# Graph attention and mixture of experts on one core: who builds the adjacency mask, and when the gate chain ends

## The chip, the core and the metric

The kernel runs on one core of a Trainium2 chip. The metric is the device time of one execution in microseconds. The engines are named as the profile names them: PE is TensorE, DVE is VectorE, ACT is ScalarE, POOL is GpSimd, SP is the engine that issues most transfers.

## What is computed

The reference takes 1354 nodes with 256 features each, and a 1354 x 1354 adjacency matrix of zeros and ones. A graph attention layer comes first, then a feed-forward layer with a shared branch and eight experts:

```python
e = leaky_relu(Wh1 + Wh2.T, 0.2)
mask = adj > 0
attention = softmax(where(mask, e, -1e12), axis=1)
negative_attention = -softmax(where(mask, -e, -1e12), axis=1)
h2 = concatenate([attention @ inp, negative_attention @ inp], axis=1) @ wtrans
x = x + elu(h2)
...
g_idx = argmax(flat @ group_gate_w.T + group_bias)      # 2 groups of 4 experts
topv, topi = top_k(softmax(e_sel), 2)                    # 2 experts of the group
out = swiglu(flat @ shared_in_w.T) @ shared_out_w.T + routed experts
x = x + out
```

## The kernel before

The queries go in tiles of 124 rows, eleven in all (tile 0 to tile 10). Every engine has its own program, written out by hand in order, and semaphores tie them together; so the order in which the code is written is the order on each engine. An opening part normalises the input, splits weights into pairs of half-precision tiles and computes tile 0's attention. `tile(1)` stands alone, tiles 2 to 9 are the steady part (in loops; DVE's last one is written out), then come `tile(T - 1)` and `last_tile()`. `tile(t)` interleaves two pieces of work: the attention of tile t, and the feed-forward layer of tile f = t - 1.

The work around the change, per tile:

- The mask. SP loads 124 rows of the adjacency matrix into `adj_sb` (float32, 1354 columns). `prepare_mask` (line 847, DVE) turns them into `madj` (bfloat16): 0 for an edge, -1e30 for none. It waits for the load and for `q_ready` of all three units of the tile before, since PE reads `madj` there.
- The maxima. `prepare_max(0)` and `prepare_max(1)` (line 855, DVE) each go over the 1354 columns of `madj` and `t_row` once. `prepare_shift` (lines 863 to 869) makes two small columns of `mcol` from them. PE transposes `mcol` (`mrow_part`, line 1182), ACT copies it to `mrow`, and PE needs it for the next tile's `shifts` (line 1191), which add mask and shift into PSUM (`q_ps`).
- The scores. Each tile has three units u = 0, 1, 2 of 4, 4 and 3 column blocks. `shifts(t, u)` on PE, `scores(t, u)` on DVE (line 888), `exps` and `highs` on ACT (lines 607, 612), `lows` on POOL (line 509), then `attend(t, u)` on PE (lines 1203 to 1208).
- The feed-forward layer of f. `hidden(f, w)` on PE (line 1244), w = 0 shared and w = 1 experts; `tanhs` on ACT (line 634); `swiglu` on DVE (lines 974, 978); `hid_high` on ACT (line 640); `hid_low` on POOL (line 518); then `shared_out` (lines 1261 to 1266) and `expert_pair(f, p)` (lines 1280 to 1284) on PE.
- The gate. `gate` on DVE picks the experts. Lines 951 to 954 compare and count, line 956 writes `cnt`, lines 960 to 965 make the weights `comb`. PE transposes `cnt` (`counts`, line 1250), ACT copies it to `cnt_t` (`cnt_copy`, line 648), and `shared_out` waits for that copy.
- The tail. `tail_start`, `tail_middle`, `tail_end` on DVE end the attention of tile t and write `y` (line 924), which PE transposes at the start of the next tile (`flat_transposes`, line 1216). `add_pair` (lines 1002, 1005) and `add_shared` (line 984) add up the output.

PE's order within a tile is: `shifts(t,0)`, `flat_transposes`, `expert_pair(f-1,3)`, `shifts(t,1)`, `gate_logits`, `hidden(f,0)`, `attend(t,0)`, `shifts(t,2)`, `hidden(f,1)`, `counts`, `attend(t,1)`, `shared_out`, `attend(t,2)`, `expert_pair(f,0)`, `mrow_part(t+1)`, `expert_pair(f,1)`, `expert_pair(f,2)`.

Of the kernel before, what the change touches and what calls it, by code (L numbers as in the profile page):

```python
# [19 lines left out]
P = 128  # L20
# [3 lines left out]
ALU = mybir.AluOpType  # L24
# [21 lines left out]
def gnn_moe_kernel(nc, x, adj, gat_w, gat_a, wtrans, ln_pair, sh_in, sh_out, sh_out_b,  # L46
# [32 lines left out]
    with ExitStack() as ctx:  # L79
# [55 lines left out]
        carrier = sb("carrier", [1, 1])  # L135

# [109 lines left out]
        madj_ready = sem("madj_ready")  # L246
        prep_chain = sem("prep_chain")
# [123 lines left out]
        def _(sp):  # L371
# [33 lines left out]
            for n in range(STAGES, len(weights)):  # L405
                load_weight(n)
                if n == STAGES + 1:
                    sp.wait_ge(madj_ready, 1)
                    for a, b in ROW_PARTS:
                        sp.dma_start(adj_sb[a:b, :], adj[R + a:R + b, :]).then_inc(adj_in, 16)  # L410
# [13 lines left out]
            sp.wait_ge(madj_ready, 2)  # L424
            for a, b in ROW_PARTS:
                sp.dma_start(adj_sb[a:b, :], adj[2 * R + a:2 * R + b, :]).then_inc(adj_in, 16)
            with sp.Fori(2, T - 2) as t:
                sp.wait_ge(madj_ready, t + 1)
                for a, b in ROW_PARTS:
                    sp.dma_start(adj_sb[a:b, :], adj[bass.ds((t + 1) * R + a, b - a), :]).then_inc(adj_in, 16)  # L430
                store(t - 2)
            sp.wait_ge(madj_ready, T - 1)
# [8 lines left out]
        def _(pool):  # L441
# [112 lines left out]
        def _(act):  # L554
            def weight_hi(n):
                src, hi, _ = weights[n]
                act.wait_ge(staged[n % STAGES], 16 * (n // STAGES + 1))
                nc.scalar.activation(flat_free(hi), stage[:, n % STAGES, :], ACT.Copy, scale=W_SCALE).then_inc(w_hi, 1)
# [25 lines left out]

            weight_hi(1)
# [78 lines left out]
            def tile(t, more):  # L664
# [12 lines left out]
                tanhs(f, 0)  # L677
                hid_high(f, 0)
# [40 lines left out]
            act.wait_ge(consts, 1)  # L719
# [25 lines left out]
        def _(dve):  # L745
# [95 lines left out]
            def prepare_mask(t, last=False):  # L841

                prep.tile(t)
                dve.wait_ge(adj_in, (t + 1) * 32)
                after(dve, q_ready, NU * t)
                r = LAST_R if last else R
                nc.vector.tensor_scalar(madj[0:r, 0:N], adj_sb[0:r, :], 0.0, -BIG, ALU.is_le, ALU.mult).then_inc(madj_ready, 1)  # L847
                dve.wait_ge(madj_ready, t + 1)
# [22 lines left out]

            def prepare(t, last=False):
                prepare_mask(t, last)
                prepare_max(0)
                prepare_max(1)
                prepare_shift(t)
# [59 lines left out]
            def gate(t):  # L936
# [16 lines left out]
                gates_c.link(nc.vector.tensor_reduce(picked[:, :], cmp_gt[:, :, :], AX_X, ALU.add))  # L953
                gates_c.link(nc.vector.tensor_scalar(picked[:, :], picked[:, :], 2.0, None, ALU.is_lt))  # L954
# [53 lines left out]
            def tile(t, more, last_next=False):  # L1008
# [14 lines left out]
                scores(t, 2)  # L1023
                if first:
                    weight_lo(11)
                    weight_lo(13)
                swiglu(f, 1)
                if more:
                    prepare(t + 1, last_next)
# [8 lines left out]
            def last_tile():  # L1038
# [6 lines left out]
                gate(f)  # L1045
                for n, p in enumerate(END_ORDER[1]):
                    add_pair(f, p, n)
# [11 lines left out]
            prepare_mask(0)  # L1059
# [28 lines left out]
            prepare_mask(1)  # L1088
# [14 lines left out]
            tile(T - 2, True, last_next=True)  # L1103
# [319 lines left out]
```

## Time and profile before

| | |
|---|---|
| time, median of 3 runs | 389.55 us (388.98 to 389.82) |
| the profiled execution: its time, its span | 389.92 us, 388.1 us |
| PE busy | 335.8 us, 87% of the span |
| DVE busy | 316.9 us, 82% |
| ACT busy | 181.6 us, 47% |
| POOL busy | 163.2 us, 42% |

The span is the time from the first to the last instruction of the trace. The rest of the time (1.8 us here) lies around it. Busy times are sums of instructions; a matmul counts until its result has left the array, so neighbours overlap, and an instruction that waits for a port of the memory while it runs counts as busy too.

### The profile page before, as it was taken

To read this page: it belongs to the slowest core of one execution; us is meant where nothing else is said; L and a number is where in the kernel's file an instruction comes from. 1 tells how busy PE (TensorE), PEld (TensorE's weight loads), DVE (VectorE), ACT (ScalarE), POOL (GpSimd) and SP (SyncE) were. 2 spreads that over 40 slices of the span, in tenths; PEclk is the share of its full clock that TensorE was granted. 3 is DMA by queue.
4 is the path that set the end of the run, shared out by engine and by line. 5 is a ranking of instruction groups with operands and counts; after the bars stand their busy time and mean duration, and the time that the engine had idled before them with its cause. 6 is when DMAs were issued, how large, how long until landed. Compare 5 with 4: busy or idle time off the path is not lost.

```text
span 388.1 us, 8185 instructions
## 1 busy us (share of the span) xinstructions
PE 335.8 (87%) x2940; PEld 232.6 (60%) x2940; DVE 316.9 (82%) x772; ACT 181.6 (47%) x373; POOL 163.2 (42%) x141
## 2 busy tenths in 40 slices
PE   1686793798699998998998999998999999999997
PEld 0452362386268477477477478477478478488473
DVE  4889979889987987987987987987987987985564
ACT  2677483655154453453453454363364365263120
POOL 7299649155534234234234234244244244143120
PEclk9989699689899999999999999999999999999999
DMA  8989200140100200200200200200200200000000
GB/s 235 328 178 301 96 0 0 27 154 11 59 15 2 69 14 0 69 13 0 69 13 0 69 13 0 69 13 0 69 13 0 64 13 0 0 15 3 0 15 14
DMA packets 10367, 19.63 MB, mean 51 GB/s; under 512 B 1969, under 2 KB 7329, under 8 KB 10350
## 3 DMA queue, kind: packets, MB, share of 16 engines
q1 hardware_dynamic: 10344, 19.40, 17.3%
q8 instruction: 10, 0.16, 0.2%
q14 instruction: 7, 0.06, 0.0%
q10 hardware_dynamic: 6, 0.01, 0.0%
HBM read 18.01 MB, written 1.39 MB: 50 GB/s over the span
## 4 chain that ended last, share of the span: by engine, by line
DVE 44%; issue 23%; PE 21%; ACT 6%; DMA 3%; POOL 1%; SPq 1%; DVEq 1%; ACTq 0%
DVE work L888 6%; PE psum L1284 4%; PE psum L1281 4%; PE psum L1280 4%; DVE gact L974 3%; DVE madj L847 3%; DVE acc_o L1002 3%; PE psum L1244 3%; DVE cmp_gt L952 2%; DVE picked L954 2%; ACT work L607 2%; ACT work L612 2%; DMA stage<-ex_out 2%; DVE stat L865 2%; DMA work<-gat_a 1%
## 5 line engine op out<-in xcount | busy, mean ns | idle before, releaser
L509 POOL TENSOR_TENSOR work<-work 128x992 f16<-128x992 f32 (+3 forms) x33 | 64.7, 1962 | 44.2 <-ACT work L612 44.2
L1280 PE MATMUL psum<-ew,h_hi 128*128 128x512 f16 x176 | 67.6, 384 | 1.3 <-ACT h_hi L640 1.2
L1281 PE MATMUL psum<-ew,h_hi 128*128 128x512 f16 x176 | 67.7, 384 | 0.0
L1244 PE MATMUL psum<-flat_hi,in_hi 128*128 128x124 f16 (+1 forms) x352 | 59.2, 219 | 1.1 <-POOL flat_lo L513 1.1
L1244 PE MATMUL psum<-flat_lo,in_hi 128*128 128x124 f16 (+1 forms) x352 | 59.2, 219 | 0.0
L1244 PE MATMUL psum<-flat_hi,in_lo 128*128 128x124 f16 (+1 forms) x352 | 59.2, 219 | 0.0
L518 POOL TENSOR_TENSOR h_lo<-hid,h_hi 128x496 f16<-128x496 f32 (+1 forms) x22 | 36.2, 1645 | 53.4 <-ACT h_hi L640 53.4
L1203 PE MATMUL psum<-v_hi,work 128*128 128x257 f16 x242 | 54.8, 273 | 0.0
L1204 PE MATMUL psum<-v_lo,work 128*128 128x256 f16 x242 | 54.8, 273 | 0.0
L855 DVE CUSTOM_DVE_ANT_0 ttr_out<-madj,t_row 128x1354 bf16<-128x1354 bf16 x22 | 45.3, 2061 | 0.9
L1284 PE MATMUL psum<-ew,h_lo 128*128 128x512 f16 x176 | 45.2, 379 | 0.0
L888 DVE TENSOR_TENSOR work<-psum,ramp 128x496 f32<-128x496 f32 (+3 forms) x66 | 38.1, 619 | 2.4 <-issue 1.3
L640 ACT ACTIVATE h_hi<-hid 128x496 f16<-128x496 f32 (+1 forms) x22 | 13.5, 614 | 55.7 <-DVE hid L978 55.7
L607 ACT ACTIVATE work<-work 128x992 f32<-128x992 f32 (+3 forms) x33 | 31.5, 955 | 16.1 <-DVE work L888 15.9
L493 POOL TENSOR_TENSOR mv<-mv,neg_half 128x1 f32<-128x1 f32 x11 | 6.1, 554 | 73.7 <-DVE mv L918 73.7
L602 ACT ACTIVATE ramp<-s_row,t_ramp 128x124 f32 (+1 forms) x121 | 36.2, 383 | 1.7 <-DVE t_ramp L824 1.7
L1244 PEld LDWEIGHTS psum<-flat_hi,in_hi 128*128 128x128 f16 x352 | 35.6, 101 | 1.4 <-POOL flat_lo L513 1.2
L1244 PEld LDWEIGHTS psum<-flat_lo,in_hi 128*128 128x128 f16 x352 | 34.8, 99 | 0.2
L1244 PEld LDWEIGHTS psum<-flat_hi,in_lo 128*128 128x128 f16 x352 | 34.9, 99 | 0.0
L974 DVE SCALAR_TENSOR_TENSOR gact<-gact,psum 128x496 f32<-128x496 f32 (+1 forms) x22 | 14.6, 664 | 23.5 <-ACT gact L634 23.5
L1002 DVE SCALAR_TENSOR_TENSOR acc_o<-psum,comb,acc_o 128x256 f32<-128x256 f32 x43 | 20.7, 482 | 15.5 <-PE psum L1284 14.4
L612 ACT ACTIVATE work<-work 128x992 f16<-128x992 f32 (+3 forms) x33 | 31.5, 955 | 3.0
(184 smaller groups left out, 696.6 us busy)
## 6 DMA issues: line engine op xcount, KB each, us to landing
adj_sb<-adj SPq DMA_DIRECT2D x11, 592.4 KB
stage<-ex_out SPq DMA_DIRECT2D x8, 512.0 KB, 5.9
out<-acc_o SPq DMA_DIRECT2D x11, 112.0 KB
xall<-x SPq DMA_DIRECT2D x1, 1120.0 KB
xall<-x SPq DMA_DIRECT2D x2, 512.0 KB, 4.5
stage<-sh_in SPq DMA_DIRECT2D x2, 512.0 KB, 10.4
stage<-ex_in SPq DMA_DIRECT2D x2, 512.0 KB, 12.1
adj_sb<-adj SPq DMA_DIRECT2D x10, 63.5 KB
```

What stands on the lines that cost most here:

```text
L509: nc.gpsimd.tensor_tensor(scored(p_lo[:, u], t, u), scored(prob[:, u % 2], t, u), scored(p_hi[:, u], t, u), ALU.subtract).then_inc(plo_don ...
L518: nc.gpsimd.tensor_tensor(h_lo[:, w, :, 0:r], by_chunk(hid, r), h_hi[:, w, :, 0:r], ALU.subtract).then_inc(hlo_done[w], 1)
L607: nc.scalar.activation(pr, pr, ACT.Exp).then_inc(exp_done, 1)
L612: nc.scalar.activation(scored(p_hi[:, u], t, u), scored(prob[:, u % 2], t, u), ACT.Copy).then_inc(phi_done, 1)
L855: prep.link(nc.vector.tensor_tensor_reduce(out=ttr_out[:, :], in0=madj[:, 0:N], in1=t_row[:, 0:N], scale=1.0, scalar=-2 * BIG, op0=(ALU.ad ...
L888: nc.vector.tensor_tensor(o3, q3, ramp[:, j0:j0 + n, 0:rows(t)], ALU.subtract if s else ALU.add).then_inc(z_done, 1)
L1203: mm(acc_ps[s][:, 0:VW], lhsT=p_hi[:, u, s, i], rhs=v_hi[:, j0 + j, s, 0:VW], start=(j0 + j == 0), stop=False)
L1204: mm(acc_ps[s][:, 0:C], lhsT=p_hi[:, u, s, i], rhs=v_lo[:, j0 + j, s, :], start=False, stop=False)
L1244: ins = mm(bank[:, c * P:c * P + rows(t)], lhsT=a[:, w, k, cols], rhs=b[:, k, 0:rows(t)], start=(n == 0), stop=(n == len(terms) - 1))
L1280: mm(bank, lhsT=h_hi[:, 1, k, :], rhs=ew[:, 0, k, cols], start=(k == 0), stop=False)
L1281: mm(bank, lhsT=h_hi[:, 1, k, :], rhs=ew[:, 1, k, cols], start=False, stop=False)
L1284: ins = mm(bank, lhsT=h_lo[:, 1, k, :], rhs=ew[:, 0, k, cols], start=False, stop=(k == KH - 1))
```

## The change

ACT makes the mask in two passes, `Sign` and then scale and bias (`madj = sign * 1e30 - 1e30`), and DVE no longer does. ACT does it in `mask(t + 1)` between `tanhs(f, 0)` and `hid_high(f, 0)`; for tile 0 ahead of its first weight in the opening, and for tile 1 behind `highs(0, 2)`. SP may load the next rows as soon as the first pass has read `adj_sb` (`madj_sign`). On DVE the gate chain is cut in two: `gate` ends with line 953, and the rest (`gate_end`) comes behind `scores(t, 2)`. `prepare_max(0)` moves ahead of `swiglu(f, 1)`; `prepare_max(1)` and `prepare_shift` stay behind it.

```diff
+        minus_big = sb("minus_big", [P, 1])
...
+            def mask(t):
+
+                act.wait_ge(adj_in, (t + 1) * 32)
+                after(act, q_ready, NU * t)
+                nc.scalar.activation(madj[0:R, 0:N], adj_sb[0:R, :], ACT.Sign).then_inc(madj_sign, 1)
+                act.wait_ge(madj_sign, t + 1)
+                nc.scalar.activation(madj[0:R, 0:N], madj[0:R, 0:N], ACT.Identity, bias=minus_big[0:R, :], scale=BIG).then_inc(madj_ready, 1)
+
...
+            act.wait_ge(consts, 1)
+            mask(0)
             weight_hi(1)
             act.wait_ge(inp_h, T)
...
                 exps(0, 2)
                 highs(0, 2)
+                mask(1)
                 weight_hi(6)
...
                 route_exp(f)
                 tanhs(f, 0)
+                if more:
+                    mask(t + 1)
                 hid_high(f, 0)
...
-            def prepare_mask(t, last=False):
+            def prepare_start(t):
 
                 prep.tile(t)
-                dve.wait_ge(adj_in, (t + 1) * 32)
-                after(dve, q_ready, NU * t)
-                r = LAST_R if last else R
-                nc.vector.tensor_scalar(madj[0:r, 0:N], adj_sb[0:r, :], 0.0, -BIG, ALU.is_le, ALU.mult).then_inc(madj_ready, 1)
                 dve.wait_ge(madj_ready, t + 1)
...
                 gates_c.link(nc.vector.tensor_reduce(picked[:, :], cmp_gt[:, :, :], AX_X, ALU.add))
+
+            def gate_end(t):
+
                 gates_c.link(nc.vector.tensor_scalar(picked[:, :], picked[:, :], 2.0, None, ALU.is_lt))
...
                 swiglu(f, 0)
                 scores(t, 2)
+                gate_end(f)
...
+                if more:
+                    prepare_start(t + 1)
+                    prepare_max(0)
                 swiglu(f, 1)
                 if more:
-                    prepare(t + 1, last_next)
+                    prepare_max(1)
+                    prepare_shift(t + 1)
                 add_shared(f)
```

Apart from that SP waits for `madj_sign` in place of `madj_ready`, POOL sets `minus_big` once, and the compiled program of either kernel holds a single table load of ACT, at its start. PE's order is unchanged.

The first place is ACT's program within the steady loop, from the small exponential of the gate (`e`) on. Before:

```order
L644 ACTIVATE e,route<-z,route 128x8
L634 ACTIVATE gact<-psum 128x4x124
L640 ACTIVATE h_hi<-hid 128x4x124
L605 ISA
L607 ACTIVATE work<-work 128x2x3x124
L294 REGISTER_ALU
L612 ACTIVATE work<-work 128x2x3x124
L634 ACTIVATE gact<-psum 128x4x124
L648 ACTIVATE cnt_t<-psum 128x128
```

And of the changed kernel, the same stretch:

```order
L657 ACTIVATE e,route<-z,route 128x8
L647 ACTIVATE gact<-psum 128x4x124
L560 ISA
L296 REGISTER_ALU
L562 ACTIVATE madj<-adj_sb 124x1354
L564 ACTIVATE madj<-madj,minus_big 124x1354
L653 ACTIVATE h_hi<-hid 128x4x124
L618 ISA
L620 ACTIVATE work<-work 128x2x3x124
L296 REGISTER_ALU
L625 ACTIVATE work<-work 128x2x3x124
L647 ACTIVATE gact<-psum 128x4x124
```

The two passes over 1354 columns now stand between the first `tanhs` and the first `hid_high`; `exps`, `highs`, the second `tanhs` and `cnt_copy` follow behind them.

The second place is DVE's program in tile 9 (the last tile that prepares another, written out), from the gate's count (`picked`) to the first maximum. Before:

```order
L953 TENSOR_REDUCE picked<-cmp_gt 128x8
L954 TENSOR_SCALAR picked<-picked 128x8
L956 TENSOR_SCALAR cnt<-picked 128x2x8
...
L965 TENSOR_SCALAR comb<-comb,route 128x8
L974 SCALAR_TENSOR_TENSOR gact<-gact,psum 128x4x124
L978 SCALAR_TENSOR_TENSOR hid<-psum,gact 128x4x124
L888 TENSOR_TENSOR work<-psum,ramp 128x3x124 x2
L974 SCALAR_TENSOR_TENSOR gact<-gact,psum 128x4x124
L978 SCALAR_TENSOR_TENSOR hid<-psum,gact 128x4x124
L847 TENSOR_SCALAR madj<-adj_sb 114x1354
L298 MEMSET carrier 1x1
L855 ISA ttr_out,stat<-madj,t_row 128x1354
```

And of the changed kernel:

```order
L958 TENSOR_REDUCE picked<-cmp_gt 128x8
L982 SCALAR_TENSOR_TENSOR gact<-gact,psum 128x4x124
L986 SCALAR_TENSOR_TENSOR hid<-psum,gact 128x4x124
L893 TENSOR_TENSOR work<-psum,ramp 128x3x124 x2
L962 TENSOR_SCALAR picked<-picked 128x8
L964 TENSOR_SCALAR cnt<-picked 128x2x8
...
L973 TENSOR_SCALAR comb<-comb,route 128x8
L300 MEMSET carrier 1x1
L866 ISA ttr_out,stat<-madj,t_row 128x1354
L866 ISA stat 128x1
L982 SCALAR_TENSOR_TENSOR gact<-gact,psum 128x4x124
L986 SCALAR_TENSOR_TENSOR hid<-psum,gact 128x4x124
```

The end of the gate and the first maximum now fill the place between `scores(t, 2)` and the second `swiglu`; the mask is gone from DVE.

## Rows read from the trace of the kernel before

**Rows 1.** Busy time of each engine in stretches of the loop (us): PE, PEld, DVE, ACT, POOL.
```profile
186.41:215.45 29.04, 26.86 (x244) 19.25 (x243) 24.27 (x64) 13.60 (x30) 10.69 (x8) 1.00 0.10 28
215.45:244.06 28.61, 26.84 (x244) 19.25 (x243) 23.84 (x63) 13.60 (x30) 10.76 (x8) 1.00 0.10 28
...
sum 201.98, PE 187.93 PEld 134.69 DVE 168.42 ACT 95.17 POOL 74.89; mean PE 26.85 PEld 19.24 DVE 24.06 ACT 13.60 POOL 10.70
```

**Rows 2.** Waits of the whole run: who waits for whom: us, times, longest.
```profile
PE psum L1182 <- DVE mcol L869: 17.5, 11, 6.3
```

**Rows 3.** PE in order of time, one period: start, duration, idle before.
```profile
196.02 0.43 PE L1216 MATMUL psum<-ident_f,tail_sb 128*128 128x128 f32 x2 [0.21 <-DVE tail_sb L924]
...
204.90 0.48 PE L1191 MATMUL psum<-mrow,madj 128*128 128x248 f16 x3
...
208.51 0.22 PE L1250 MATMUL psum<-ident_h,cnt 128*128 128x128 f16 x1 [0.53 <-DVE hid L978]
...
211.84 0.27 PE L1261 MATMUL psum<-so_hi,h_hi 128*128 128x256 f16 x1 [0.48 <-ACT cnt_t L648]
...
218.95 0.28 PE L1182 MATMUL psum<-ident_h,mcol 128*128 128x128 f16 x2 [0.96 <-DVE mcol L869]
```

**Rows 4.** ACT in order of time, the same period.
```profile
203.64 0.56 ACT L634 ACTIVATE gact<-psum 128x496 f32<-128x496 f32 x1
208.40 0.62 ACT L640 ACTIVATE h_hi<-hid 128x496 f16<-128x496 f32 x1 [4.20 <-DVE hid L978]
209.30 0.82 ACT L607 ACTIVATE work<-work 128x744 f32<-128x744 f32 x1 [0.29 <-DVE work L888]
210.24 0.82 ACT L612 ACTIVATE work<-work 128x744 f16<-128x744 f32 x1
210.97 0.56 ACT L634 ACTIVATE gact<-psum 128x496 f32<-128x496 f32 x1
211.43 0.27 ACT L648 ACTIVATE cnt_t<-psum 128x128 f16<-128x128 f16 x1
```

**Rows 5.** Groups of ACT's instructions: count, busy us, mean ns of one.
```profile
L590 ACT ACTIVATE t_row<-psum 128x1354 f32<-128x1354 f32 x1 | 1.3, 1282 | 0.0
...
L563 ACT ACT_TABLE_LOAD x1 | 1.3, 1283 | 0.8 <-PEq L1414 0.8
```

**Rows 6.** DVE in order of time, the same period.
```profile
203.54 2.14 DVE L952 TENSOR_TENSOR cmp_gt<-cmp_gt,cmp_eq 128x64 f32<-128x64 f32 x1
...
208.28 0.99 DVE L888 TENSOR_TENSOR work<-psum,ramp 128x372 f32<-128x372 f32 x2
211.56 0.67 DVE L974 SCALAR_TENSOR_TENSOR gact<-gact,psum 128x496 f32<-128x496 f32 x1 [2.30 <-ACT gact L634]
...
212.86 0.86 DVE L847 TENSOR_SCALAR madj<-adj_sb 124x1354 bf16<-124x1354 f32 x1
213.76 1.57 DVE L855 CUSTOM_DVE_ANT_0 ttr_out<-madj,t_row 128x1354 bf16<-128x1354 bf16 x1
...
215.38 2.36 DVE L855 CUSTOM_DVE_ANT_0 ttr_out<-madj,t_row 128x1354 bf16<-128x1354 bf16 x1
```

**Rows 7.** POOL in order of time, the same period.
```profile
203.53 2.07 POOL L509 TENSOR_TENSOR work<-work 128x992 f16<-128x992 f32 x1 [0.90 <-ACT work L612]
209.09 1.13 POOL L518 TENSOR_TENSOR h_lo<-hid,h_hi 128x496 f16<-128x496 f32 x1 [3.49 <-ACT h_hi L640]
...
213.75 2.56 POOL L518 TENSOR_TENSOR h_lo<-hid,h_hi 128x496 f16<-128x496 f32 x1 [1.02 <-ACT h_hi L640]
```

**Rows 8.** ACT's copy of the score row `t_row` in the opening, in order of time.
```profile
26.92 1.28 ACT L590 ACTIVATE t_row<-psum 128x1354 f32<-128x1354 f32 x1
```

**Rows 9.** DVE in the opening: the first maximum.
```profile
29.94 2.39 DVE L855 CUSTOM_DVE_ANT_0 ttr_out<-madj,t_row 128x1354 bf16<-128x1354 bf16 x1
```

**Rows 10.** PE's waits in the opening and in tile 1, in order of time.
```profile
41.07 1.33 PE L1358 MATMUL psum<-ident_b,t_parts 128*3 128x128 bf16 x11 [5.43 <-DVE t_parts L833]
...
103.47 0.28 PE L1182 MATMUL psum<-ident_h,mcol 128*128 128x128 f16 x2 [3.11 <-DVE mcol L869]
```

More of the change, by code:

```diff
@@ L246, in gnn_moe_kernel @@
         madj_ready = sem("madj_ready")
+        madj_sign = sem("madj_sign")
         prep_chain = sem("prep_chain")
@@ L407, in _ @@
                 if n == STAGES + 1:
-                    sp.wait_ge(madj_ready, 1)
+                    sp.wait_ge(madj_sign, 1)
                     for a, b in ROW_PARTS:
@@ L422, in store @@
                         sp.dma_start(dst, acc_o[a:b, :]).then_inc(out_stored, 16)
-            sp.wait_ge(madj_ready, 2)
+            sp.wait_ge(madj_sign, 2)
             for a, b in ROW_PARTS:
@@ L427, in _ @@
             with sp.Fori(2, T - 2) as t:
-                sp.wait_ge(madj_ready, t + 1)
+                sp.wait_ge(madj_sign, t + 1)
                 for a, b in ROW_PARTS:
@@ L431, in _ @@
                 store(t - 2)
-            sp.wait_ge(madj_ready, T - 1)
+            sp.wait_ge(madj_sign, T - 1)
             for a, b in LAST_PARTS:
@@ L456, in _ @@
                                         pattern=[[-1, P]], channel_multiplier=1)
+            nc.gpsimd.memset(minus_big[:, :], -BIG)
             nc.gpsimd.memset(madj[:, :], 1.0)
@@ L718, in _ @@
             nc.scalar.activation(t_rows[:, :], t_rows_ps[0:3, 0:NP], ACT.Copy).then_inc(t_rows_done, 1)
-            act.wait_ge(consts, 1)
             act.wait_ge(t_rows_done, 1)
@@ L870, in prepare_shift @@
                 prep.done()
[L872 to L876, printed above, removed]
             def scores(t, u):
@@ L1006, in add_pair, with tile @@
                                                in1=acc_o[:, :], op0=ALU.mult, op1=ALU.add).then_inc(pair_used, 1)
-            def tile(t, more, last_next=False):
+            def tile(t, more):
                 f = t - 1
@@ L1045, in last_tile @@
                 gate(f)
+                gate_end(f)
                 for n, p in enumerate(END_ORDER[1]):
@@ L1057, in v_low @@
                                                op0=ALU.mult, op1=ALU.subtract).then_inc(vl_done, 1)
-            prepare_mask(0)
+            prepare_start(0)
             weight_lo(1)
@@ L1087, in _ @@
             v_low(T - 1)
-            prepare_mask(1)
+            prepare_start(1)
             prepare_max(0)
@@ L1102, in _ @@
                 tile(t, True)
-            tile(T - 2, True, last_next=True)
+            tile(T - 2, True)
             tile(T - 1, False)
```

## The prediction

> **What bounds the kernel now.** I read the busy times by stretch first, because most of the run is one period repeated: seven periods of the loop take 201.98 us, 28.85 us each, and PE is busy for 187.93 us of them [rows 1]. That leaves PE 14.05 us idle, 2.0 us a period. Two kinds of period alternate, one of 29.04 us and one of 28.61 us; PE's work is the same in both (26.86 and 26.84 us), so only the idle time differs, 2.18 against 1.77 us. DVE is busy for 24.06 us a period. So PE is close to its floor of 26.86 us, and a change can win at most what PE waits for, 2.0 us in each of the eight tiles 2 to 9.
>
> Next, which waits are these. The list of waits puts the shift column first (`mcol`, 17.5 us over the run, most of it in the opening tiles) [rows 2]. In the period from 186.41 PE waits four times: 0.21 us for `y`, 0.53 us ahead of `counts`, 0.48 us ahead of `shared_out`, 0.96 us for `mcol` [rows 3]; together the 2.18 us. All but the third end with DVE, and that one with ACT, whose second `tanhs` and `cnt_copy` come behind a late `hid_high` and a late `scores(t,2)` [rows 4]. So DVE's order sets all of PE's waits. DVE is not short of time, though: it stands idle for 2.30 us ahead of the second `swiglu` [rows 6] and does mask, both maxima and shift only then.
>
> A third thing is in the rows of DVE and POOL together. The comparison of line 952 has 64 elements and takes 2.14 us; it starts at 203.54 us, when POOL has just begun `lows(t,1)` (203.53 us, 2.07 us), and both end together [rows 6, 7]. POOL's `hid_low` takes 2.56 us in place of 1.13 when the first maximum runs beside it, and then the second maximum takes 2.36 us in place of 1.57 [rows 6, 7]. The two engines exclude each other for whole instructions.
>
> **The change, term by term.** *DVE* loses the mask, 0.86 us a tile [rows 6]. The first maximum, 1.57 us, and the gate's end, about 1.1 us, move into the 2.30 us ahead of the second `swiglu`. The gate's end no longer stands before the first `swiglu` and `scores(t,2)`. What DVE has left behind the second `swiglu` is one maximum and the shift, so `mcol` is ready some 2.5 to 3 us earlier than 218.9 us.
>
> *ACT* gains two passes over 1354 columns, which the trace doesn't show. The nearest row of that width takes 1.28 us [rows 5]; two and a handover of 0.12 us (210.12 to 210.24 in [rows 4]) are 2.68 us, the low end. Scaling 0.82 us for 744 columns in full gives 1.49 us each, 3.10 us in all, the high end. I take the middle, 2.9 us. The pair can't start before PE's `shifts(t,2)` has ended, 204.90 + 0.48 us, plus about 0.07 us: 205.45 us. The first `tanhs` has ended by then (203.64 + 0.56 us). The mask ends at 208.35 us. Queued behind it are `hid_high`, `exps`, `highs`, `tanhs` and `cnt_copy`, and PE waits for the last. Instructions of ACT that don't depend on each other overlap by 0.09 us (210.24 + 0.82 against 210.97 us), so `hid_high` starts at 208.26, `exps` at 208.79 (0.62 less 0.09), `highs` at 209.73 (0.94 on, as from 209.30 to 210.24), `tanhs` at 210.46 (0.73 on), `cnt_copy` at 210.92 (0.46 on), and PE's `shared_out` at 211.33 us (0.41 on, as from 211.43 to 211.84) [rows 3, 4]. Without any wait PE would be there at 211.84 - 0.53 - 0.48 = 210.83 us. So one wait of 0.50 us stays on this path: ACT is now what PE waits for, but less than before. The ends of the mask's price make it 0.28 and 0.70 us.
>
> The Trainium skill ("ScalarE: Activation LUTs", Rules for kernel authors) advises VectorE over ScalarE for such arithmetic, which speaks against this change; the 0.86 us against some 2.9 us bears it out, but the choice here is by who has the time. From the cost formula on that page (section What ACT_TABLE_LOAD costs), 1.31 and 1.41 us for the passes, an estimate by it would be 2.84 us with the handover and a wait of 0.44 us.
>
> *The other waits.* With 1.37 us of `swiglu` and 0.99 us of scores ahead of it, `cnt` could be late for `counts`. It isn't, if the gate itself is earlier, and I expect that: `y` is no longer late, so `scores(t,0)` moves up by about 0.7 us against PE, POOL starts `lows(t,0)` and ends it as much earlier, the gate's blocked `z` operation gets through earlier, and line 952 comes before `lows(t,1)` rather than with it. Then `cnt` is ready near 206.7 us, against 207.98 us, when PE gets to `counts`. For `mcol`: the second maximum can start when POOL's `lows(t,2)` ends, about 212.5 us; then POOL takes the ports for `hid_low` (1.13 us, [rows 7]), and the small operations of the shift come behind it. That gives `mcol` near 216.1 us, against PE's `mrow_part` near 217.2 us: 1.1 us to spare. `y` follows with about the same margin. If the cover of 1.1 us goes, each us beyond it costs 1 us a tile.
>
> The sum for eight tiles: 8 x (2.0 - 0.5) = 12.0 us won.
>
> *The opening.* ACT makes tile 0's mask ahead of a weight, two row sums and `t_row`, so `t_row` starts 2.7 to 2.9 us later than 26.92 us [rows 8]. DVE's first maximum waited until 29.94 us because of its own mask and a weight [rows 9]; it now waits for `t_row`, which ends near 31.0 us. That is 1.1 us late, before the exclusion by POOL's weight splitting, whose instructions of 1 to 2 us can round it up to 2.2 us or down to 0.4 us. PE waits 5.43 us for what DVE makes next (`t_parts`) [rows 10], so the delay goes through. I take 1.0 us lost. Tile 1's mask lies under POOL's `lows` of tile 0, which held DVE's anyhow: nothing. In tile 1 the first maximum pushes the second `swiglu` back by some 3 us, so PE waits some 3 us more ahead of `expert_pair(0,0)`, and the wait of 3.11 us for `mcol` goes [rows 10]; they cancel to within 1 us. Tile 10 and the last tile have no mask, and PE has no wait there that DVE's gate ends: nothing. Earlier loads by SP change nothing, since none is waited for.
>
> Together -12.0 + 1.0 = -11.0 us. The profiled execution took 389.92 us, 0.37 us above the median of 389.55 us. So 378.9 us against it and about 378.6 us against the median.
>
> **The rivals.** *PE's waits only move in part.* If line 952 keeps meeting `lows(t,1)`, the gate ends 2 us later, `cnt` is ready at about 208.5 us, and `shared_out` starts near 211.53 us: a wait of 0.70 us, 1.3 us won a tile, 380.2 us in all. For it speaks that the tie was 10 ns in the rows shown; against it that `scores(t,0)` moves up.
>
> *DVE stays the bound.* The Trainium skill ("SBUF — State Buffer", Who interferes with whom) says that the engine that starts first keeps the shared ports for its whole instruction, even against a DVE operation with two inputs there. As a mechanism of this kernel: if the shift's small operations or a maximum are caught once more than I have counted, by 1.1 to 2.1 us, the margin of 1.1 us is gone and PE waits up to 1 us more a tile. Then little more than the mask's 0.86 us is won: 8 x 0.86 - 1.0 = 5.9 us, 383.7 us. The rows of 2.56 and 2.36 us show that it happens once a tile already.
>
> *Slower: ACT's pair is much dearer than a plain copy.* The place is the same chain behind `tanhs`; each us more is a us more of PE's wait. With 1.0 us lost in the opening, it decides where PE's wait reaches 1.9 us, that is a pair of 4.3 us. Two table loads of 1.28 us each [rows 5] per mask would do it: 2.9 + 2.6 = 5.5 us, a wait of 3.1 us, 8 x 1.1 + 1.0 + 2.6 = 12.4 us lost, 402.0 us. Against it stands that the compiled program has one load only, and no row of ACT with over 1000 columns costs over 1.5 us.
>
> *The opening costs much more.* ACT is 2.8 us late there, and if all of it and another block of 2.1 us reach PE, 4.9 us are lost in place of 1.0: 382.5 us.
>
> **How the numbers follow.** The forecast case, 376 to 380 us, has 0.5; the partial one 0.2; DVE as the bound 0.14; a dear opening 0.08; slower 0.05; nothing gained, by several of these, 0.03. The price of the mask moves the forecast by 1.6 us either way and the opening by 1.2 us, so its lower end is about 375.5 us. The range 375.0 to 384.0 us leaves out the slow case and the ends. A measurement of this kernel tells about 0.2% (0.8 us) from no change: faster 0.93, same 0.02, slower 0.05.
>
> **What would show it.** The period of the loop at 27.4 us; ACT's two passes at 1.3 and 1.4 us; PE waiting for `cnt_t` by 0.4 to 0.6 us, and no longer for `mcol` and `y` in tiles 2 to 9; line 952 (957 now) at 0.2 us; POOL's second `hid_low` behind the second maximum; PE's first wait for `t_parts` 0.4 to 2.2 us later. It is wrong if PE still waits for `mcol` in the loop, if the passes take over 3.1 us together, or if the opening shifts by over 3 us.

## The result, and the profile after

The changed kernel takes 374.46 us, the median of 4 runs (373.70 to 375.38), against 389.62 us for the kernel before on the same chip. The ratio is 0.9614, with a 95% interval from 0.9589 to 0.964: 3.9% faster. The forecast was 378.6 us; the measured time lies 0.5 us below the low end of its range. The profiled execution took 375.38 us with a span of 373.5 us, 14.6 us less span than before.

The busy times of the loop come first. The first row stands for six equal periods (tiles 3 to 8), the second is that of tile 9, and the sum is over all seven (columns as in [rows 1]):

```profile
163.34:190.27 26.93, 26.31 (x245) 19.43 (x244) 24.01 (x61) 16.13 (x31) 10.64 (x7) 1.00 0.10 30
...
298.00:324.78 26.78, 26.30 (x244) 19.34 (x243) 21.18 (x61) 16.02 (x31) 10.63 (x7) 1.00 0.02 5
sum 188.37, PE 184.18 PEld 135.90 DVE 165.18 ACT 112.80 POOL 74.42; mean PE 26.31 PEld 19.41 DVE 23.60 ACT 16.11 POOL 10.63
```

The period is 26.93 us in tiles 3 to 8; it was 29.04 or 28.61. Look at PE's own column: it does the same work as before and is busy for 26.31 us, not for the 26.85 us of [rows 1]. The floor under the forecast has moved, and that turns out to be the main finding.

PE's waits in the stretch from 136 to 298 us (six periods) are one line now:

```profile
PE psum L1264 <- DVE cnt L964: 3.7, 6, 0.6
```

And PE in order of time around it; the rows of line 1258 are the last two matmuls of `hidden(f,1)`, line 1264 is `counts`, line 1275 `shared_out`:

```profile
202.33 0.22 PE L1258 MATMUL psum<-flat_lo,in_hi 128*128 128x124 f16 x1
202.38 0.22 PE L1258 MATMUL psum<-flat_hi,in_lo 128*128 128x124 f16 x1
203.23 0.23 PE L1264 MATMUL psum<-ident_h,cnt 128*128 128x128 f16 x1 [0.62 <-DVE cnt L964]
...
205.93 0.27 PE L1275 MATMUL psum<-so_hi,h_hi 128*128 128x256 f16 x1
```

Of the four waits of [rows 3], those for `y`, `cnt_t` and `mcol` are gone; the one ahead of `counts` has grown from 0.53 to 0.62 us. ACT in the same period:

```profile
200.04 1.33 ACT L562 ACTIVATE madj<-adj_sb 124x1354 bf16<-124x1354 f32 x1 [1.21 <-PE psum L1205]
201.41 1.43 ACT L564 ACTIVATE madj<-madj,minus_big 124x1354 bf16<-124x1354 bf16 x1
202.74 0.60 ACT L653 ACTIVATE h_hi<-hid 128x496 f16<-128x496 f32 x1
203.24 0.81 ACT L620 ACTIVATE work<-work 128x744 f32<-128x744 f32 x1
204.16 0.82 ACT L625 ACTIVATE work<-work 128x744 f16<-128x744 f32 x1
204.89 0.57 ACT L647 ACTIVATE gact<-psum 128x496 f32<-128x496 f32 x1
205.35 0.27 ACT L661 ACTIVATE cnt_t<-psum 128x128 f16<-128x128 f16 x1
```

The pair takes 2.80 us from start to end, and `cnt_t` is there about 0.17 us before PE gets to `shared_out` (205.76 against 205.93 us; 205.76 is the start of the copy and 0.41 us, the distance from copy to `shared_out` in [rows 3, 4]). DVE and POOL, the answer to [rows 6, 7]:

```profile
198.22 2.09 DVE L957 TENSOR_TENSOR cmp_gt<-cmp_gt,cmp_eq 128x64 f32<-128x64 f32 x1
...
202.99 0.18 DVE L964 TENSOR_SCALAR cnt<-picked 128x16 f16<-128x16 f32 x1
...
207.40 1.56 DVE L866 CUSTOM_DVE_ANT_0 ttr_out<-madj,t_row 128x1354 bf16<-128x1354 bf16 x1
...
209.12 0.85 DVE L874 TENSOR_TENSOR stat<-stat,st_col 128x1 f32<-128x1 f32 x1
...
210.64 0.17 DVE L880 TENSOR_SCALAR mcol<-stat 128x2 f16<-128x2 f32 x1
```

```profile
198.15 2.08 POOL L512 TENSOR_TENSOR work<-work 128x992 f16<-128x992 f32 x1 [0.84 <-ACT work L625]
203.41 1.13 POOL L521 TENSOR_TENSOR h_lo<-hid,h_hi 128x496 f16<-128x496 f32 x1 [3.18 <-ACT h_hi L653]
...
208.28 1.67 POOL L521 TENSOR_TENSOR h_lo<-hid,h_hi 128x496 f16<-128x496 f32 x1 [0.77 <-ACT h_hi L653]
```

Here line 957 (952 before) still starts together with `lows(t,1)`, 0.07 us behind it, and still takes 2.1 us. `cnt`, behind it and behind the first `swiglu` and `scores(t,2)`, is ready at 203.17 us, and PE's `counts` follows at once. `mcol` is ready at 210.81 us, 1.1 us before PE's `mrow_part` at 211.91 us.

It is so in tiles 3 to 8. In tile 2 and in tile 9 line 957 is ahead of `lows(t,1)`, and PE waits at another place. Tile 9:

```profile
305.66 0.22 DVE L957 TENSOR_TENSOR cmp_gt<-cmp_gt,cmp_eq 128x64 f32<-128x64 f32 x1
...
313.51 0.27 PE L1275 MATMUL psum<-so_hi,h_hi 128*128 128x256 f16 x1 [0.48 <-ACT cnt_t L661]
```

Line 957 takes 0.22 us (0.23 in tile 2), `counts` isn't waited for, and PE waits 0.48 us ahead of `shared_out` (0.47 in tile 2).

In the opening, ACT's `t_row` and PE's first wait for DVE (the answer to [rows 8, 10]):

```profile
29.64 1.28 ACT L603 ACTIVATE t_row<-psum 128x1354 f32<-128x1354 f32 x1
```

```profile
42.20 1.33 PE L1372 MATMUL psum<-ident_b,t_parts 128*3 128x128 bf16 x11 [5.88 <-DVE t_parts L848]
```

`t_row` is 2.72 us later and PE 1.13 us. The starts of `shifts(t,0)` split the 14.6 us of span: at tile 0 the changed kernel is 1.05 us behind (49.46 against 48.41 us), at tile 1 0.56 us, at tile 2 0.07 us (108.18 against 108.11 us). Tiles 2 to 9 take 216.60 us instead of 230.78: 14.18 us won. The rest, tile 10 and the last tile, takes 48.72 instead of 49.21 us. These are starts of one execution of each kernel; the runs of the changed kernel lie 1.7 us apart.

### The profile page after: what moved, and what is told of

Read it like the earlier page. It is cut to its first block, busy times and chain, and to the rows that moved or that the text cites. A ratio compares the mean times of both kernels' runs of the same rounds, so it can differ in the third digit from the quotient of the medians.

```text
span 373.5 us, 8223 instructions
## 1 busy us (share of the span) xinstructions
PE 331.6 (89%) x2940; PEld 234.7 (63%) x2940; DVE 303.6 (81%) x761; ACT 209.0 (56%) x395; POOL 158.9 (43%) x142
## 4 chain that ended last, share of the span: by engine, by line
PE 54%; DVE 23%; issue 11%; ACT 6%; DMA 4%; POOL 1%; SPq 1%; DVEq 0%; ACTq 0%
PE psum L1298 10%; PE psum L1294 9%; PE psum L1295 9%; DVE work L893 5%; PE psum L1258 4%; PE psum L1222 4%; PE psum L1217 4%; PE psum L1218 4%; DVE cmp_gt L957 3%; DMA stage<-ex_out 2%; PE psum L1205 2%; DMA work<-gat_a 2%; PE psum L1188 2%; DVE gact L982 1%; PE psum L1275 1%
## 5 line engine op out<-in xcount | busy, mean ns | idle before, releaser
L512 POOL TENSOR_TENSOR work<-work 128x992 f16<-128x992 f32 (+3 forms) x33 | 68.7, 2084 | 42.0 <-ACT work L625 42.0
L1217 PE MATMUL psum<-v_hi,work 128*128 128x257 f16 x242 | 54.8, 273 | 0.0
L521 POOL TENSOR_TENSOR h_lo<-hid,h_hi 128x496 f16<-128x496 f32 (+1 forms) x22 | 31.4, 1429 | 52.4 <-ACT h_hi L653 52.4
L866 DVE CUSTOM_DVE_ANT_0 ttr_out<-madj,t_row 128x1354 bf16<-128x1354 bf16 x22 | 37.3, 1694 | 6.3 <-issue 6.3
L640 ACT ACTIVATE flat<-psum,lnsb 128x128 f32<-128x128 f32 x22 | 8.9, 454 | 48.9 <-PE psum L1230 48.9
L1222 PE MATMUL psum<-v_hi,work 128*128 128x257 f16 x242 | 32.0, 272 | 0.0
```

The lines of the kernel that those rows point to most:

```text
L512: nc.gpsimd.tensor_tensor(scored(p_lo[:, u], t, u), scored(prob[:, u % 2], t, u), scored(p_hi[:, u], t, u), ALU.subtract).then_inc(plo_don ...
L866: prep.link(nc.vector.tensor_tensor_reduce(out=ttr_out[:, :], in0=madj[:, 0:N], in1=t_row[:, 0:N], scale=1.0, scalar=-2 * BIG, op0=(ALU.ad ...
L1217: mm(acc_ps[s][:, 0:VW], lhsT=p_hi[:, u, s, i], rhs=v_hi[:, j0 + j, s, 0:VW], start=(j0 + j == 0), stop=False)
L1222: ins = mm(acc_ps[s][:, 0:VW], lhsT=p_lo[:, u, s, j * P:(j + 1) * P], rhs=v_hi[:, j0 + j, s, 0:VW], start=False, stop=(j0 + j == T - 1))
```

## The experiments

Nine kernels were run, in the order in which they stand here. Two questions led them: which part of the change brings what, and why the loop gained 14.2 us where 12.0 were forecast. Each ratio is against the kernel before on the same chip, with its 95% interval. In the diffs, ... marks what is left out.

**Only the order of DVE.** The mask stays on DVE, directly ahead of the first maximum (in `prepare_start`), and goes from ACT, for tiles 0 and 1 too; SP waits for `madj_ready` again. All the rest is the changed kernel.

```diff
-                if more:
-                    mask(t + 1)
...
+                nc.vector.tensor_scalar(madj[0:r, 0:N], adj_sb[0:r, :], 0.0, -BIG, ALU.is_le, ALU.mult).then_inc(madj_ready, 1)
```

> This kernel has DVE's new order (end of the gate behind the scores of unit 2, first maximum ahead of the second swiglu) and SP's and ACT's old program: DVE makes the mask, directly ahead of the first maximum. Theory A (the order won the time, the mask's move little): DVE's margin of about 1 us ahead of mrow_part pays for the 0.86 us of the mask, so the period of the loop stays at 26.9 to 27.3 us and the kernel takes 373 to 378 us. Theory B (each us taken off DVE is a us won): 8 x 0.86 = 6.9 us of the gain of 15 us go, 381 us.

Measured: 385.0 us (382.6 to 386.34), ratio 0.9851 (0.9794 to 0.9908). Both theories were too fast, by 7 and by 4 us. Two periods of the loop, and line 949 there (957 in the changed kernel) with POOL's `lows(t,1)` at the same moment, first in a long period, then in a short one:

```profile
166.59:195.55 28.96, 26.73 (x245) 19.16 (x244) 26.49 (x63) 13.48 (x29) 9.79 (x8) 1.00 0.09 28
195.55:222.83 27.28, 26.58 (x244) 19.14 (x243) 24.55 (x63) 13.47 (x29) 9.87 (x7) 1.00 0.10 29
```

```profile
174.92 2.13 DVE L949 TENSOR_TENSOR cmp_gt<-cmp_gt,cmp_eq 128x64 f32<-128x64 f32 x1
...
203.85 0.23 DVE L949 TENSOR_TENSOR cmp_gt<-cmp_gt,cmp_eq 128x64 f32<-128x64 f32 x1
```

```profile
174.90 2.07 POOL L512 TENSOR_TENSOR work<-work 128x992 f16<-128x992 f32 x1 [0.89 <-ACT work L615]
...
203.85 2.17 POOL L512 TENSOR_TENSOR work<-work 128x992 f16<-128x992 f32 x1 [0.91 <-ACT work L615]
```

POOL first by 20 ns: DVE takes 2.13 us for 64 elements. No difference in the printed start: DVE takes 0.23 us and POOL 0.10 us more. The period differs by 1.68 us. In all four long periods line 949 takes over 2 us, in the short ones 0.2 us. In the long one PE waits 1.52 us at `counts`, in the short one no wait is listed there. The Trainium skill says that a DVE instruction with two SBUF inputs contends with a GpSimd instruction that reads SBUF, and that "issue order, not op shape, decides who blocks" ("SBUF — State Buffer", Who interferes with whom); this trace agrees where the printed starts tell the order, while with equal ones it can't be read which came first. The order alone brings about 1.5%.

The rows also show why it isn't more. The mask of DVE, now behind `gate_end`, meets POOL's `lows(t,2)`, in tiles 2 to 8:

```profile
181.52 2.29 DVE L850 TENSOR_SCALAR madj<-adj_sb 124x1354 bf16<-124x1354 f32 x1
181.49 1.60 POOL L512 TENSOR_TENSOR work<-work 128x744 f16<-128x744 f32 x1 [0.92 <-ACT work L615]
```

It takes 2.29 us there, in place of 0.86 in [rows 6]. So at this place the mask costs DVE 2.3 us and not 0.9. Line 954, one of the two steps to `cnt`, takes 1.06 us for 8 elements beside POOL's `hid_low`, in place of 0.17. Neither theory counted either.

**Only the mask on ACT.** DVE keeps the old order.

```diff
                 gate(f)
+                gate_end(f)
                 swiglu(f, 0)
                 scores(t, 2)
-                gate_end(f)
...
+                swiglu(f, 1)
                 if more:
                     prepare_start(t + 1)
                     prepare_max(0)
-                swiglu(f, 1)
-                if more:
                     prepare_max(1)
```

> The other half alone: ACT makes the mask in two passes, DVE keeps its old order (whole gate ahead of the first swiglu, both maxima behind the second). Theory A: PE still waits for mcol, y, counts and cnt_t, only 0.5 to 1.4 us less a tile in all: period 27.7 to 28.5 us, 380 to 386 us. Theory B: 0.86 us and more a tile won on DVE, 375 to 380 us. On PE's busy time: if a wait also costs the tail of the matmul before it (about 0.15 to 0.2 us a wait, counted as busy), PE is busy for about 26.8 us a period here as before, with as many waits as before; if PE's busy time is its work alone, it is 26.3 us as in the changed kernel.

Measured: 380.5 us (379.99 to 382.15), ratio 0.976 (0.9714 to 0.9805). PE's waits of one period:

```profile
163.47 0.43 PE L1229 MATMUL psum<-ident_f,tail_sb 128*128 128x128 f32 x2 [0.21 <-DVE tail_sb L929]
...
175.96 0.22 PE L1263 MATMUL psum<-ident_h,cnt 128*128 128x128 f16 x1 [0.53 <-DVE hid L986]
179.30 0.27 PE L1274 MATMUL psum<-so_hi,h_hi 128*128 128x256 f16 x1 [0.48 <-ACT cnt_t L661]
...
184.41 1.03 PE L1297 MATMUL psum<-ew,h_lo 128*128 128x512 f16 x4
185.53 0.28 PE L1195 MATMUL psum<-ident_h,mcol 128*128 128x128 f16 x2
```

Of [rows 3] the waits for `y`, at `counts` and for `cnt_t` are as they were. The fourth, for `mcol`, is still there and only shorter: the matmuls ahead of it end at 185.44 us and line 1195 starts at 185.53, and DVE finished `mcol` at 185.47. These 0.09 us are too short for the list of waits. The period here is 28.16 us (27.73 us in three later ones), as theory A had it, and PE is busy for 26.85 us of it, as before, with as many waits as before. The product of the two ratios is 0.9851 x 0.976 = 0.9615, close to 0.9614 for the whole change. Each ratio is uncertain by about half a per cent, so this doesn't show that the parts add up exactly. Each part alone gains, and all runs with the mask moved (379.99 to 382.15 us) lie under all those with the order alone (382.6 to 386.34).

**The counts early.** `gate_end` is cut once more; the two instructions that make `cnt` go back in front of the first `swiglu`.

```diff
...
                 gate(f)
+                gate_count(f)
                 swiglu(f, 0)
                 scores(t, 2)
                 gate_end(f)
...
```

> The changed kernel, but lines 962 and 964 (the count and cnt) stand at the end of gate again, ahead of the first swiglu; only the weights comb come behind the scores. PE's only wait in a period, 0.62 us ahead of counts, should go. Theory A (the wait moves): cnt_t, which ACT copies behind the second tanhs, comes at 6.35 us after the start of shifts(t,2), 0.6 to 0.7 us later than PE would need it, so the wait turns up ahead of shared_out and the time stays within 1 us of 374.5. Theory B (the wait was all): period 26.2 us, 8 x 0.75 = 6 us won, 368.5 us.

Measured: 373.29 us (372.16 to 375.67), ratio 0.9561 (0.9524 to 0.9599). The period is 26.77 us, and the one wait of PE has changed its place:

```profile
206.68 0.27 PE L1280 MATMUL psum<-so_hi,h_hi 128*128 128x256 f16 x1 [0.47 <-ACT cnt_t L661]
```

With `counts` out of the way, this is the wait of 0.50 us that the prediction worked out along ACT's chain. It had been hidden behind the one that the prediction held to be gone. Theory A was right on this. The median is 1.2 us below 374.5, a little outside its 1 us, and the intervals of this ratio and of the changed kernel's overlap, so a gain over the changed kernel isn't shown.

**Counts and their copy early.** On top of that, ACT asks for `cnt_copy` directly behind `hid_high(f, 0)`.

```diff
                 hid_high(f, 0)
-                if first:
-                    cnt_copy(f)
+                cnt_copy(f)
                 exps(t, 2)
                 highs(t, 2)
                 tanhs(f, 1)
-                if not first:
-                    cnt_copy(f)
```

> As e3, and ACT copies cnt_t directly behind the first hid_high in every tile, no longer behind the second tanhs. Neither wait should be left: PE busy throughout, period 26.2 us if a wait costs its idle time and some 0.15 us of the tail before it (26.93 - 0.62 - 0.15), 26.3 us if it costs the idle time alone: 8 x 0.7 = 5.6 us less than the changed kernel, about 369 us. Rival: the copy holds ACT ahead of exps(t,2) until PE has come to counts, attend(t,2) is late and the time stays at 373 to 375 us.

Measured: 369.8 us (368.86 to 371.06), ratio 0.9469 (0.943 to 0.9507), below both kernels, and about the 369 us expected. PE in the first period and in the second, which stands for the other five as well, and the place where the changed kernel waits:

```profile
136.41:162.54 26.13, 26.13 (x244) 19.41 (x243) 23.70 (x61) 16.12 (x31) 10.46 (x7) 1.00 0.11 31
162.54:188.88 26.34, 26.34 (x244) 19.38 (x243) 23.91 (x62) 16.12 (x31) 10.49 (x7) 1.00 0.10 30
```

```profile
201.20 0.22 PE L1260 MATMUL psum<-flat_hi,in_lo 128*128 128x124 f16 x1
201.25 0.22 PE L1266 MATMUL psum<-ident_h,cnt 128*128 128x128 f16 x1
```

No wait is listed in the loop, and PE is busy for the whole period: the floor is 26.13 us, not 26.86. These rows also say why. A matmul of 124 columns is shown as 0.22 us long, but the next starts 0.05 us after it. In a stream the last 0.17 us of each lie under the next one. Ahead of a wait nothing covers them, so they are counted as busy, though PE has nothing to do. I call them the drain of that matmul. The profile models the ends of matmuls, so what follows goes by starts. In the changed kernel `counts` could have started at 202.38 + 0.05 = 202.43 us; it started at 203.23, 0.80 us later, and the wait was shown as 0.62. And 26.93 - 26.13 is 0.80 us. A wait costs its shown length and some 0.17 us more.

The kernel before shows the same at each of its waits. Set its period from 195.22 us beside this one from 136.41, matmul by matmul. It falls back by 0.37 us where 0.21 is shown (`y`), by 0.69 for 0.53, by 0.65 for 0.48 and by 1.13 for 0.96. The second matmul of `flat_transposes` adds 0.05. That is 2.89 us of the 2.90 between 29.03 and 26.13.

The second period here is 0.21 us longer than the first, though no wait is shown. The rows name the place, `flat_transposes` (line 1232), which reads `y`, in the first period and in the second:

```profile
136.83 0.38 PE L1232 MATMUL psum<-ident_f,tail_sb 128*128 128x128 f32 x2
...
163.11 0.43 PE L1232 MATMUL psum<-ident_f,tail_sb 128*128 128x128 f32 x2
```

```profile
136.14 0.41 DVE L926 TENSOR_SCALAR tail_sb<-tail_sb,mv 128x256 f32<-128x256 f32 x1
...
162.56 0.40 DVE L926 TENSOR_SCALAR tail_sb<-tail_sb,mv 128x256 f32<-128x256 f32 x1
```

It starts 0.42 us after the period's start in the first and 0.57 us in the second, where DVE ends `y` at 162.96 us, 0.15 us before. In the kernel before, where a wait for `y` is shown, line 1216 follows the end of `y` by 0.15 us as well. So a wait of 0.15 us for `y` is left in six of the seven periods, and the drain covers all of it. The expectation set 26.2 us for a wait with its drain against 26.3 us for the shown idle time alone; the 26.34 us of most periods would speak for the second, and only this wait tells them apart.

**The copy alone.** The changed kernel with the diff of ACT just shown, and `cnt` late.

> The changed kernel with one edit on ScalarE: the copy of the transposed counts (cnt_t) is asked for directly behind the shared unit's hidden part in the loop, ahead of exps(t, 2), while VectorE still makes the counts late. In the changed kernel the counts are transposed by 203.46 us and ScalarE's copy ran at 205.35 us, which is 0.17 us before TensorE wanted it. Theory A (the gain of e4_count_and_copy over e3_count_early came from the pair of both edits; the copy alone can't move anything, since the counts come late): ScalarE stands at the copy until about 203.5 us instead of starting the exponentials at 203.24, the wait of TensorE at counts (0.62 us) stays, period 26.9 to 27.1 us, 374 to 376.5 us. Theory B (the place of the copy alone gives the gain, the early counts nothing): period 26.4 us, 370 us.

Measured: 373.7 us (372.8 to 374.75), ratio 0.956 (0.9524 to 0.9596). ACT at the copy, and a period of the loop:

```profile
202.91 0.60 ACT L653 ACTIVATE h_hi<-hid 128x496 f16<-128x496 f32 x1
203.66 0.28 ACT L661 ACTIVATE cnt_t<-psum 128x128 f16<-128x128 f16 x1 [0.15 <-PE psum L1261]
```

```profile
190.44:217.38 26.94, 26.32 (x245) 19.44 (x244) 24.00 (x61) 16.24 (x31) 10.20 (x7) 1.00 0.10 30
```

The period is that of the changed kernel and PE's wait for `cnt` stays at 0.6 us: theory A holds, and theory B's 370 us lies outside the runs (372.8 to 374.75). The time is 0.3 us under theory A's own range.

**Tile 1 in the old order**, on top of the early counts and copy.

```diff
+                if first:
+                    swiglu(f, 1)
                 if more:
                     prepare_start(t + 1)
                     prepare_max(0)
-                swiglu(f, 1)
+                if not first:
+                    swiglu(f, 1)
```

> e4_count_and_copy (369.8 us) with one edit on VectorE: tile 1 alone keeps the old order, swiglu(f, 1) ahead of the first maximum of prepare. Theory A (the new order costs tile 1 its h_hi wait of 2.8 us, since the hidden part of the expert pair comes late behind a maximum while VectorE also makes late weights): that wait falls to about 1.2 us as before, the maxima come later and the wait at mcol grows by less than that, tile 1 to 2 gets 0.5 to 2 us shorter, 368 to 369.5 us. Theory B (the wait moves from h_hi to mcol, as it stood before the change with 3.1 us there): no change or up to 1 us longer, 369.5 to 371 us. The loop's period stays 26.34 us in both.

Measured: 369.29 us (367.19 to 370.16), ratio 0.9447 (0.9416 to 0.9478). The wait ahead of `expert_pair(0,0)`, 2.75 us in e4_count_and_copy, is gone altogether, and one of 2.26 us for `mcol` has come instead. Tile 2's `shifts` come at 105.19 instead of 106.28 us, but 0.43 us of that was there before tile 1 and 0.26 us are given back in tile 2. The intervals overlap widely: the wait moves, and no gain is shown. The two theories, 368 to 369.5 and 369.5 to 371 us, aren't told apart by it.

**Tile 0's mask on DVE**, in the changed kernel.

```diff
-            mask(0)
...
+            nc.vector.tensor_scalar(madj[0:R, 0:N], adj_sb[0:R, :], 0.0, -BIG, ALU.is_le, ALU.mult).then_inc(madj_ready, 1)
             prepare_start(0)
...
```

SP and ACT count `madj_sign` from one less, since tile 0 no longer gives it.

> The changed kernel with tile 0's mask made by VectorE in one pass as before the change; all later masks stay on ScalarE. Theory A (the opening's 1.05 us at tile 0's first shifts is the price of ScalarE's pair there, and tile 1 and its waits swallow it by tile 2's start): tile 0's shifts come at 48.4 to 48.7 us instead of 49.46, tile 2 starts within 0.3 us of 108.18, the whole within 0.4 us of the changed kernel (374.5 us). Theory B (the 1.05 us are carried to the end): 1 us less, 373.4 us. The loop's period stays 26.93 us in both.

Measured: 374.03 us (373.72 to 374.93), ratio 0.9581 (0.9554 to 0.9608). Tile 0's `shifts` come at 48.95 us, so half of the 1.05 us is given back and not all of it, as I had expected. Tile 2's `shifts` come at 106.48 us, 1.7 us before the changed kernel's, which neither theory said. Some 0.5 us of that was there before tile 1. For the rest the granted clock differs between the two executions (it is the third number from the end of a row). First the changed kernel, then this one:

```profile
76.00:84.00 8.00, 6.79 (x70) 6.52 (x71) 7.86 (x14) 5.78 (x8) 5.18 (x3) 0.79 0.69 198
```

```profile
76.00:84.00 8.00, 6.73 (x98) 6.39 (x98) 7.82 (x14) 4.98 (x6) 6.42 (x3) 1.00 0.70 206
```

In the changed kernel part of these 8 us ran at 1.2 GHz in place of 2.4, and the stretch counts 70 matmuls in place of 98. Just before, PE had waited 0.98 us ahead of line 1236 and 0.56 us ahead of line 1258; in this kernel it waited 0.27 and 1.27 us there. The matmuls of line 1258 start every 0.10 us there from 78.3 to 81.6 us, and every 0.05 us here. From 92 to 108 us the two don't differ in sum (0.92 and 0.87 in the halves there, 0.80 and 0.99 here). The kernel before has 0.79 from 76 to 84 us as well, e3_count_early has 1.00, so nothing shows that tile 0's mask decides it. The medians, 374.03 and 374.46 us, have ratios whose intervals overlap: whether the opening's 1.05 us reach the end stays open.

**A third pass on ACT.** The changed kernel with one more `Sign` between the two passes of every mask.

```diff
...
+                nc.scalar.activation(madj[0:R, 0:N], madj[0:R, 0:N], ACT.Sign).then_inc(madj_more, 1)
+                act.wait_ge(madj_more, t + 1)
...
```

> The changed kernel with a third pass on ScalarE in every mask (Sign of the signs in place, between the two passes; the result is the same). It adds 1.33 to 1.43 us to ScalarE a tile, directly ahead of hid_high(f, 0). Theory A (ScalarE's chain to the copied counts has only 0.17 us to spare at TensorE, and the chain through exps(t, 2) and hid_high no more than about 0.5 us): TensorE waits 1.2 us more a period behind the late copy or the late hidden part, period 27.9 to 28.3 us, 383 to 387 us. Theory B (ScalarE at 60% busy has room, the pass lies beside TensorE's work): period 26.9 to 27.2 us, 375 to 377 us, plus 1 us in the opening.

Measured: 384.76 us (384.0 to 386.09), ratio 0.986 (0.9821 to 0.9898). A period, and PE's waits in the next one:

```profile
165.00:193.14 28.14, 26.48 (x245) 19.36 (x243) 23.42 (x61) 17.39 (x32) 10.61 (x7) 1.00 0.09 28
```

```profile
206.09 0.23 PE L1267 MATMUL psum<-ident_h,cnt 128*128 128x128 f16 x1 [0.61 <-DVE cnt L967]
...
210.00 0.27 PE L1278 MATMUL psum<-so_hi,h_hi 128*128 128x256 f16 x1 [1.05 <-ACT cnt_t L664]
```

Theory A holds: ACT is busy for 17.4 of 28.1 us and yet is what PE waits for. One wait more than in the changed kernel, and PE's busy time is 0.17 us higher again (26.48). The shown waits and two drains, 0.61 + 1.05 + 2 x 0.17, are 2.00 us; the period is 28.14 - 26.13 = 2.01 us over the floor.

**All that helped**: early counts and copy, tile 1 in the old order, tile 0's mask on DVE.

> All that helped, together: the early counts and the early copy of e4_count_and_copy (369.8 us), tile 1 in VectorE's old order as in e6_first_tile_old (369.3 us), tile 0's mask by VectorE as in e7_opening_mask_dve. Theory A (no wait of TensorE is left in the loop, so the period is its own work at 26.1 to 26.4 us; tile 0's mask on VectorE gives the opening back 0.3 to 0.5 us, as tile 0's shifts come at 48.9 us in place of 49.2 to 49.7): 368.3 to 369.3 us. Theory B (what the opening gains, tile 1 swallows): 369.3 us again, within 0.3. No case is seen in which the loop changes.

Measured: 368.06 us (367.39 to 368.74), ratio 0.9437 (0.9414 to 0.946), the lowest median of all, with a span of 366.1 us. It is 0.24 us under theory A's range. Its interval overlaps that of e6_first_tile_old; what is shown beyond the changed kernel is the loop without waits (26.3 us a period).

## Why the prediction was right in direction and too small

*The sum.* The span became 14.6 us shorter where I had 11.0. Of the 3.6 us between, 2.2 are in tiles 2 to 9 (14.2 for 12.0), 0.9 in the opening and tiles 0 and 1 (0.1 lost for 1.0), and 0.5 in tile 10 and the last tile.

*The floor of PE, 26.86 us.* This is the step that failed. I read PE's busy time in the loop as the least that a period can take, and so "a change can win at most what PE waits for, 2.0 us". The busy time held the drain of the last matmul ahead of each of four waits. The loop without listed waits shows 26.13 us at its shortest. The busy times rise with the number of waits in a period: none 26.13, one 26.31, two 26.48 (e8_third_pass), three 26.73 (the long periods of e1_reorder_alone), four 26.85 (the kernel before, and e2_mask_alone with its short fourth). The rise is not exactly even: the short periods of e1_reorder_alone have two waits and 26.58, and where `y` is one of them, its second matmul also starts 0.05 us later. Counted so, a long period was 2.9 us over its floor (29.04 - 26.13), made of 2.18 us shown and four drains. The Trainium skill has the number in a rule that I passed over: a single matmul lasts (398 + N)/2.4 ns at the full clock, while in a stream the next can start after its N columns ("TensorE: Matmul & The Clock Gate", Single matmul latency; What happens when you issue a matmul). The constant, 166 ns, agrees with the 0.16 to 0.17 us by which the starts above fall back beyond each shown wait.

The short periods of the kernel before fit as well. They have the same four waits, with 0.11 us shown at `counts` in place of 0.53, and line 952 takes 0.23 us in them and not 2.1. So what I took for two kinds of period was the same tie of DVE and POOL falling two ways.

*ACT's chain leaves 0.50 us at `shared_out`.* The chain was right: the pair took 2.80 us where I took 2.9, started 0.52 us after the start of `shifts(t,2)` (199.52 us) where I had 0.55, and `cnt_copy` came 5.31 us after the pair's start, where I had 5.47. My estimate by the formula of the Trainium skill, 1.31 and 1.41 us for the two passes ("ScalarE: Activation LUTs", What ACT_TABLE_LOAD costs), agrees with the groups of the trace within 2%:

```profile
L564 ACT ACTIVATE madj<-madj,minus_big 124x1354 bf16<-124x1354 bf16 x11 | 15.7, 1425 | 0.4
L562 ACT ACTIVATE madj<-adj_sb 124x1354 bf16<-124x1354 f32 x11 | 14.6, 1331 | 9.6 <-PE psum L1205 9.6
```

But in tiles 3 to 8 PE didn't wait there, since it had waited at `counts` before; with that wait removed, 0.47 us appear at `shared_out`. That the one wait left a tile was nearly of the size I gave it (0.62 for 0.50 us) is luck: it stands at another place and has another cause. Only in tiles 2 and 9, with 0.47 and 0.48 us at `shared_out`, did it come as forecast.

*Line 957 comes before `lows(t,1)`, and `cnt` in time.* Wrong in tiles 3 to 8. In tiles 2 and 9 line 957 takes 0.2 us, as line 952 did there before the change. I let the gate chain move up together with `lows(t,0)`, but not `lows(t,1)`. From the start of the tile's first `shifts` line 957 starts at +7.95 us (before: 203.54 - 195.22 = +8.32) and `lows(t,1)` at +7.88 us (before +8.31): the two moved up by 0.37 and 0.43 us, together. That was the mechanism of the rival "waits only move in part", whose price I put at `shared_out` (0.70 us) and which is paid at `counts` (0.62 us shown, 0.80 in fact). The rival's 380.2 us was too high for the same reason as the forecast.

*The sum for the loop.* Corrected by these two: four waits worth 2.18 + 4 x 0.17 less one of 0.80 are 2.06 us; measured are 29.04 - 26.93 = 2.11 us in a long period, and 14.18 us in eight, with the shorter periods among them. Against my 2.0 - 0.5 a tile, both terms were mis-sized, the first by its four drains and the second by one drain and 0.12 us. In tiles 3 to 9 that makes 13.4 us (201.75 - 188.37), 2.9 more than my 10.5: the drains of three waits a tile, 3.6 us, less 0.1 us a tile by which the wait that stayed was longer than I allowed. Tile 2 won 0.80 us (28.23 after 29.03) and not my 1.5, since its wait for `y` grew from 0.71 to 1.24 us.

*The opening, 1.0 us lost.* Right where I put it (1.13 us at `t_parts`, `t_row` 2.72 us later), but in these two executions hardly anything of it is left at tile 2: 1.05 us behind at tile 0, 0.56 at tile 1, 0.07 at tile 2. In tile 1 the wait ahead of `expert_pair(0,0)` grew by 1.6 us, not 3, that for `counts` by 1.1 us, and the 3.11 us for `mcol` went. That they cancel so closely is luck, as is that tiles 0 and 1 give back just what the opening lost. Why tile 0 gave back 0.5 us isn't settled. The clock isn't what tells the two kernels apart here: from 68 to 137 us it is 0.91 before and 0.90 after.

*Tile 10 and the last tile, taken as nothing.* They gave 0.49 us, at two places of tile 10. `flat_transposes`, with a wait of only 0.01 us shown, cost 0.23 us before, and `shared_out`, with 0.10 us shown, cost 0.26; both waits are gone. This is the same error again: a wait costs its drain too, however short it is shown.

*Rivals.* No wait for `mcol` in the loop: DVE is not the bound, and the 1.1 us to spare are as forecast (POOL's second `hid_low` starts during the second maximum, at 208.28 us, takes 1.67 us in place of 2.56, and line 874 behind it takes 0.85 us). The pair doesn't cost 4.3 us, but e8_third_pass shows what a dearer mask does: 1.36 us more on ACT made the period 1.21 us longer.

## What to carry to other kernels

The floor of an engine is not its busy time while it still waits: for PE, take the drain ahead of each wait off, and count it as gain when the wait goes. Compare starts of the same matmul in two periods to find the waits that the drain covers. Take the waits of a period in order, and ask of each what the next would be if it were gone, since a longer one hides one that is already due (`counts` hid `shared_out` here). Two instructions that meet at a port and hang on the same cause will meet again when that cause moves; work on one of them alone, or take the late result off the path as e4_count_and_copy does.

## What the runs showed of the hardware

A wait of PE cost about 0.17 us more than its row shows (0.80 us for 0.62, 0.64 for 0.47), and one shorter than that isn't shown at all (0.15 us in e4_count_and_copy). Which of DVE and POOL gets the memory first was decided within 20 ns, and cost an operation of 64 elements 0.2 or 2.1 us; in e1_reorder_alone the whole loop's period takes 27.28 or 28.96 us by it. A mask of DVE over 1354 columns takes 0.86 us alone and 2.29 us beside a POOL operation of 1.60 us.
